# A selective scan with a quantised MLP beside it: the diagonals of B made by GpSimd in the projection and loaded, and the first tile of each scan stage led through idle PSUM banks

**Profile.** One profiled execution on the slowest core, in us unless ns is written; L12 is line 12 of the kernel. 1 busy time (PEld: TensorE's weight loads), 2 busy tenths in 40 slices (PEclk: granted clock), 3 DMA queues, 4 the chain that ended last, 5 costly groups with the idle time before them and its releaser, 6 DMA issues. The chain is left out here.

```text
span 3086.9 us, 64202 instructions; the slowest of 8 cores (3064.5 to 3086.9 us)
## 1 busy us (share of the span) xinstructions
PE 2040.5 (66%) x23758; PEld 1347.7 (44%) x23758; DVE 2615.4 (85%) x2663; ACT 2290.4 (74%) x3135; POOL 1806.9 (59%) x1553
## 2 busy tenths in 40 slices
PE   1223389997899735666666676664676676577777
PEld 1122255554444425555555565553343333344443
DVE  6988857665888779998998999897999999998984
ACT  6978855554555547899889889985888888688882
POOL 6989821111444453334434533415999999889983
PEclk9999999999999856686776667676888989888988
DMA  5668644446433210100100010005211110222222
GB/s 205 240 195 258 213 147 148 137 137 219 160 131 118 107 38 20 37 20 20 34 23 20 19 38 20 20 2 98 84 35 26 26 38 24 62 83 72 68 85 91
DMA packets 114313, 271.32 MB, mean 88 GB/s; under 512 B 35056, under 2 KB 39440, under 8 KB 111952
## 3 DMA queue, kind: packets, MB, share of 16 engines
q1 hardware_dynamic: 101264, 222.29, 22.4%
q0 software_dynamic: 12736, 44.83, 4.7%
HBM read 186.35 MB, written 80.74 MB: 87 GB/s over the span
## 5 line engine op out<-in xcount | busy, mean ns | idle before, releaser
L1656 DVE TENSOR_TENSOR_SCAN s_hb<-s_ab,h_sb,s_psu 128x896 f32<-128x896 f32 (+1 forms) x512 | 820.5, 1662 | 63.1 <-PE s_psu L1442 47.5
L1227 DVE SCALAR_TENSOR_TENSOR pf_E<-pf_E,pf_psu 128x1344 f32<-128x1344 f32 x512 | 776.2, 1552 | 92.0 <-PE pf_psu L1110 44.3
L1697 POOL TENSOR_TENSOR s_hcb<-s_hb,s_Crep 128x896 bf16<-128x896 f32 (+1 forms) x512 | 766.1, 1529 | 46.2 <-DVE s_hb L1656 43.7
L1170 ACT ACTIVATE pf_E<-pf_D,A_sb 128x1344 f32<-128x1344 f32 x512 | 705.1, 1424 | 92.4 <-DVE pf_E L1227 88.5
L1110 PE MATMUL pf_psu<-pf_Bd,pf_dxT 128*128 128x64 bf16 x10752 | 540.9, 220 | 290.1 <-DVE pf_E L1227 285.6
L1110 PEld LDWEIGHTS pf_psu<-pf_Bd,pf_dxT 128*128 128x128 bf16 x10752 | 484.2, 115 | 365.7 <-issue 363.9
L1617 ACT ACTIVATE s_ab<-s_dt,A_sb 128x896 f32<-128x896 f32 (+1 forms) x512 | 439.1, 871 | 43.5 <-DVE s_hb L1656 41.8
L1180 POOL TENSOR_SCALAR pf_dt<-pf_dt 128x512 f32<-128x512 f32 x96 | 127.2, 1325 | 470.4 <-ACT pf_dt L1135 468.9
L1442 PE MATMUL s_psu<-s_Bd,s_dxT 128*128 128x64 bf16 x5632 | 278.5, 203 | 185.5 <-DVE s_hb L1656 172.9
L1442 PEld LDWEIGHTS s_psu<-s_Bd,s_dxT 128*128 128x128 bf16 x5632 | 237.7, 104 | 332.8 <-issue 312.9
L1452 PE MATMUL s_psy<-s_hcb,eye_sb 128*128 128x512 bf16 (+1 forms) x768 | 267.1, 414 | 33.4 <-POOL s_hcb L1697 32.0
(11 more groups left out here) (149 smaller groups left out, 3930.0 us busy)
## 6 DMA issues: line engine op xcount, KB each, us to landing
w_xl<-x_pre SPq DMA_DIRECT2D x42, 512.0 KB, 5.5
sxc<-c_xc SPq DMA_DIRECT2D x48, 448.0 KB, 2.5
pf_xct<-sxc SPq DMA_DIRECT2D x16, 1344.0 KB, 6.1
w_x<-wg SPq DMA_DIRECT2D x22, 512.0 KB, 4.8
w_xl<-x_own SPq DMA_DIRECT2D x22, 512.0 KB, 5.3
w_x<-wu SPq DMA_DIRECT2D x22, 512.0 KB, 3.8
w_x<-wdn SPq DMA_DIRECT2D x16, 512.0 KB, 4.8
f_wl<-inwT POOLq DMA_DIRECT2D x16, 512.0 KB, 5.0
```

The costliest lines, as they stand in the source:

```text
L1170: act.activation(out=Eb[k % 4][:], in_=Db[et % 2][:, t0:t0 + CW], func=AF.Exp, scale=A_sb[:, col:col + 1])._wait_ge(b_cs.sem, et + 1).then ...
L1227: v.scalar_tensor_tensor(Eb[k % 4][:], Eb[k % 4][:], 1.0, ps_u[k % 2][:, 0:CW], ALU.mult, ALU.mult, accum_out=acc[:, col, c:c + 1])._wait_ ...
L1656: v.tensor_tensor_scan(hb[k % 4][:, 0:width(w)], ab[k % 4][:, 0:width(w)], ps_u[k % 2][:, 0:width(w)], h0_sb[:, col:col + 1], ALU.mult, AL ...
L1697: pool.tensor_tensor(hcb[k % 4][:, 0:wd], hb[k % 4][:, 0:wd], Crep[:, n, 0:wd], ALU.mult)._wait_ge(s_h.sem, k + 1).then_inc(s_hc.up())
```

**Old kernel.**

| | us |
|---|---|
| time before, median of 3 (lowest to highest) | 3086.84 (3086.34 to 3089.39) |
| the profiled execution's own time | 3088.75 |
| its span, core 3 (the slowest) | 3086.9 |
| spans of the odd cores 1, 3, 5, 7 | 3084.4, 3086.9, 3082.1, 3083.1 |
| spans of the even cores 0, 2, 4, 6 | 3071.4, 3064.5, 3066.5, 3067.6 |
| core 3: VectorE busy | 2615.4 (85%) |
| core 3: ScalarE busy | 2290.4 (74%) |
| core 3: TensorE busy | 2040.5 (66%) |
| core 3: GpSimd busy | 1806.9 (59%) |

**Computes.**

```python
xn = _layernorm(x)                                   # (4, 4096, 1024)
x = x + _L0_attn_ref(xn, ...) + _L0_ffn_ref(xn, ...)

# _L0_attn_ref: D_MODEL 1024, D_INNER 2048, D_STATE 16, DT_RANK 64
x = _rmsnorm(resid, norm_w)
skip = x @ skip_w.T
x = silu(_causal_depthwise_conv(x @ in_w.T, conv_w, conv_b))   # 4 taps
A = -exp(A_log)
delta = softplus(x @ wd1.T @ wd2.T + wd2_b)
Bm = x @ wb.T
Cm = x @ wc.T
# per token t, channel e, state n:
h = exp(delta[t, e] * A[e, n]) * h + (delta[t, e] * x[t, e]) * Bm[t, n]
y[t, e] = sum_n h[e, n] * Cm[t, n]
y = ((y + x * W_D) * silu(skip)) @ out_w.T
return resid + y

# _L0_ffn_ref: every operand quantised in blocks of 16 to FP4 and back, I = 2816
h = silu(fp4_linear(x, w_gate)) * fp4_linear(x, w_up)
return fp4_linear(h, w_down)
```

**Modification.** The projection now turns each group's B with TensorE, GpSimd makes that group's diagonals during the next group's units, and SyncE stores them to DRAM (`sBd`). The last group's diagonals are made in the next stage: on odd cores by GpSimd in channel tiles 1 to 4 of the prefix, on even cores ahead of GpSimd's products of the scan. The prefix and the scan load their diagonals from `sBd`, in four parts by state; VectorE makes none. At the scan's chunk boundaries the loads are queued as the old diagonals come free.

For the first channel tile of the prefix the work is split in two halves of the tokens: delta goes through the two product banks (`ps_u`) instead of the one small bank, VectorE takes the clamp and the rounded product, and GpSimd makes the other product and the low part by halves. The second half's transposes run behind the first products (steps 7 to 9). In the scan's first tile VectorE makes the product and the low part, through the banks of `ps_u`.

```diff
 # project
+                def store_diagonals(sp, g):
+                    nt, a0 = groups[g][2], groups[g][3] // 128
+                    sp.wait_ge(c_dg.sem, NS * (g + 1))
+                    sp.dma_start(out=sBd[:, :, a0:a0 + nt, :].rearrange("p n a k -> p n (a k)"),
+                                 in_=dg[g % 2][:, :, 0:nt * 64]).then_inc(st_d.up(16), 16)
...
-                for s in st_x + [st_b] + stored:
+                store_diagonals(sp, NG - 2)
+                for s in st_x + [st_b, st_d] + stored:
...
+                def turn_b(pe, n, g):
+                    pe.wait_ge(c_dl.sem, 2 * g + 1)
+                    for j in range(groups[g][2]):
+                        mi = pe.transpose(spare(n, g)[:, 32 * j:32 * j + 32], bcb[DTR:, j * 128:(j + 1) * 128],
+                                          eye_sb[DTR:DTR + 2 * NS, DTR:DTR + 2 * NS])
+                    return mi
...
+                def diagonal(pool, g, i):
+                    nt = groups[g][2]
...
+                    pool.tensor_tensor(dg[g % 2][:, i, 0:nt * 64].rearrange("p (j k) -> p j k", k=64),
+                                       eye2_sb[:].unsqueeze(1).broadcast_to((128, nt, 64)),
+                                       bt_sb[:, 0:nt, i].unsqueeze(-1).broadcast_to((128, nt, 64)),
+                                       ALU.mult)._wait_ge(c_be.sem, g + 1).then_inc(c_dg.up())
...
+                    g, i = (n - 3) // ET - 1, (n - 3) % ET
+                    if 0 <= g < NG - 1:
+                        diagonal(pool, g, i)
+                for i in range(NS - 3, NS):
+                    diagonal(pool, NG - 2, i)
...
+    def load_diagonals(sp, Bd, q, a0, nt, b0, b1, sem):
+        for h in range(2):
+            j0, j1 = (b0 + 1 - h) // 2, (b1 + 1 - h) // 2
             for r in range(2):
...
+                sp.dma_start(out=Bd[64 * r:64 * r + 64, 4 * q:4 * q + 4, h, j0:j1, :].rearrange(
+                    "p n j k -> p n (j k)"), in_=sBd[64 * h:64 * h + 64, 4 * q:4 * q + 4, a0 + j0:a0 + j1, :].rearrange(
+                        "p n j k -> p n (j k)")).then_inc(sem.up(16), 16)
...
 # prefix_state
-                d_sync(sp)
...
+                for c in range(2):
+                    sp.dma_start(out=xct[:, c * CW:(c + 1) * CW], in_=sxc[0:128, c * CW:(c + 1) * CW]).then_inc(
+                        b_ld.up(16), 16)
+                for c in range(2):
+                    for q in range(4):
+                        load_diagonals(sp, Bd, q, 0, NB // 2, c * NB // 2, (c + 1) * NB // 2, b_be if c else b_bd[q])
...
-                    if et == 0 and n == 0:
-                        pe.wait_ge(b_bd.sem, (t0 + CW) // 64)
-                    if g == 0:
+                    if et == 0:
+                        if c == 0:
+                            pe.wait_ge(b_bd[n // 4].sem, 64)
+                        elif n == 0:
+                            pe.wait_ge(b_be.sem, 256)
...
+                for c in range(2):
+                    cs, bs = slice(c * CW, (c + 1) * CW), slice(c * NB // 2, (c + 1) * NB // 2)
+                    pool.tensor_tensor(xct[:, cs], dtile[:, cs], xct[:, cs], ALU.mult)._wait_ge(
+                        b_hi0.sem, c + 1).then_inc(b_dx.up())
+                    pool.tensor_tensor(hl[:, bs, 1, :], x3[:, bs, :], hl[:, bs, 0, :], ALU.subtract)._wait_ge(
+                        b_dx.sem, 2 * c + 1).then_inc(b_dx.up())
...
-                for tb in range(B1):
-                    diagonal(v, tb)
+                for c in range(2):
+                    d = dtile[:, c * CW:(c + 1) * CW]
+                    v.tensor_scalar(d, d, EXP80, None, ALU.min)._wait_ge(b_ex.sem, c + 1).then_inc(b_mn0.up())
+                for c in range(2):
+                    bs = slice(c * NB // 2, (c + 1) * NB // 2)
+                    v.wait_ge(b_ld.sem, 32)
+                    v.tensor_tensor(hl[:, bs, 0, :], dtile[:].rearrange("p (a t) -> p a t", t=64)[:, bs, :],
+                                    xct[:].rearrange("p (a t) -> p a t", t=64)[:, bs, :], ALU.mult)._wait_ge(
+                                        b_ex.sem, 3 + c).then_inc(b_hi0.up())
...
-                        if et == 0 and g < NS - 2:
-                            for tb in range(B1 + g * (NB - B1) // (NS - 2), B1 + (g + 1) * (NB - B1) // (NS - 2)):
-                                diagonal(v, tb)
...
 # scan_own
-                d_sync(sp)
                 load_x(sp, 0)
                 for q in range(4):
+                    load_B(sp, 0, q)
                     load_C(sp, 0, q)
                 load_skip_weights(sp, 0)
                 load_xr(sp, 0)
                 load_x(sp, 1)
+                if late:
+                    for q in range(4):
+                        store_late(sp, late, q, rows[:, 4 * q:4 * q + 4, :], d_dg, d_st)
+                    sp.wait_ge(d_st.sem, 64)
...
                         for q in range(4):
+                            sp.wait_ge(s_u.sem, NS * w + 4 * (q + 1))
+                            load_B(sp, w + 1, q)
                             sp.wait_ge(s_hc.sem, NS * w + 4 * (q + 1))
                             load_C(sp, w + 1, q)
...
-                d_vector(v)
-                for n in range(NS):
-                    diagonal(v, 0, n)
+                wd = width(0)
+                v.wait_ge(s_ld[0].sem, 16)
+                v.tensor_tensor(dxt[:, 0:wd], dtile[0][:, 0:wd], xct[0][:, 0:wd], ALU.mult)._wait_ge(
+                    s_ex.sem, 2).then_inc(s_dx0.up())
+                v.wait_ge(s_dx0.sem, 1)
+                v.tensor_tensor(hl[:, 0:wd // 64, 1, :], dxt[:, 0:wd].rearrange("p (a t) -> p a t", t=64),
+                                hl[:, 0:wd // 64, 0, :], ALU.subtract)._wait_ge(s_hi.sem, 1).then_inc(s_dx0.up())
...
-                    if n == NS - 1 and w % ET == ET - 1 and w + 1 < U:
-                        for m in range(NS):
-                            diagonal(v, w // ET + 1, m)
...
-                product(pool, 0)
-                low_term(pool, 0)
+                if late:
+                    for i in range(NS):
+                        late_diagonal(pool, late, i, rows[:, i, :], d_dg)
```

More of the change, by code:

```diff
@@ L810, in project @@
         tap = sb("c3_tap", [128, 3])
+        dg = [sb(f"c3_dg{j}", [128, NS, 7 * 64], BF16) for j in range(2)]
         ps_x = [ps(f"c3_psx{j}", [128, 2 * CH]) for j in range(3)]
@@ L823, in project, with spare @@
         st_b = Sem(nc, "c_st_b")
+        c_e2 = Sem(nc, "c_dve_eye2")
+        c_bt = Sem(nc, "c_pe_bt")
+        c_be = Sem(nc, "c_act_bt")
+        c_dg = Sem(nc, "c_pool_diag")
+        st_d = Sem(nc, "c_st_diag")
+        turn_at = {ET * (g + 1) + 4: g for g in range(NG - 1)}
+        def spare(n, g):
+            return ps_x[n % 3][:, GM:GM + 16 * groups[g][2]].bitcast(BF16)
         def gsize(n):
@@ L927, in take, with take_b @@
                         c_dl.up())
+                def take_b(act, n, g):
+                    if g > 0:
+                        act.wait_ge(c_dg.sem, NS * g)
+                    nt = groups[g][2]
+                    act.activation(out=bt_sb[:, 0:nt, :],
+                                   in_=spare(n, g).rearrange("p (j m) -> p j m", m=2 * NS)[:, :, 0:NS],
+                                   func=AF.Copy).then_inc(c_be.up())
                 for n in range(NU + 3):
@@ L978, in _ @@
                         c_xc.sem, n + 1).then_inc(c_xb.up())
[L984 to L993, removed]
-            for r in range(2):
[L995 to L1014, removed]
@@ new lines, in late_diagonal, with store_late @@
+    def late_diagonal(pool, group, i, row, sem):
+        nt = group[2]
+        pool.tensor_tensor(row.rearrange("p (j k) -> p j k", k=64),
+                           eye2_sb[:].unsqueeze(1).broadcast_to((128, nt, 64)),
+                           bt_sb[:, 0:nt, i].unsqueeze(-1).broadcast_to((128, nt, 64)),
+                           ALU.mult).then_inc(sem.up())
+    def store_late(sp, group, q, rows, ready, sem):
+        nt, a0 = group[2], group[3] // 128
+        sp.wait_ge(ready.sem, 4 * (q + 1))
+        sp.dma_start(out=sBd[:, 4 * q:4 * q + 4, a0:a0 + nt, :].rearrange("p n j k -> p n (j k)"),
+                     in_=rows).then_inc(sem.up(16), 16)
@@ L1036, in prefix_state @@
         onescol = ps_k[:, 0:1]
[L1037 to L1040, removed]
+        rows = [sb(f"pf_row{j}", [128, 4, 64 * late[2]], BF16) for j in range(2)]
+        HP = P // 2
+        halves = [[(c * CW + b0, min(CH, CW - b0)) for b0 in range(0, CW, CH)] for c in range(2)]
+        pieces0 = halves[0] + halves[1]
         pt = ps_t[:].bitcast(BF16)
@@ L1046, in prefix_state @@
         b_k = Sem(nc, "b_dve_const")
-        b_bd = Sem(nc, "b_dve_bd")
+        b_bd = [Sem(nc, f"s_ld_bd{q}") for q in range(4)]
+        b_be = Sem(nc, "b_ld_bd")
+        d_dg = Sem(nc, "d_pool_diag")
+        d_st = Sem(nc, "d_st_diag")
+        b_mn0 = Sem(nc, "b_dve_min")
+        b_hi0 = Sem(nc, "b_dve_hi")
         b_dx = Sem(nc, "b_pool_dx")
@@ L1073, in _, with first_delta @@
```

(120 more changed lines are left out.)

135 lines of the change are left out of this document (82 added, 53 removed).

**Outcome.** The kernel now needs 0.58% less time.

The changed kernel took 3072.24 us (median of 5 runs, 3068.26 to 3123.42) against 3089.06 us before (5 runs, 3086.34 to 3095.93); the ratio is 0.9942 with a 95% interval of 0.9929 to 0.9956. In the profiled execution (3073.41 us) core 1 ends last, at 3071.9 us; the odd cores end at 3062.8 to 3071.9 us and the even ones at 3057.1 to 3061.2 us.

The account below looks back on a forecast made before the run. Even cores were to end last, at 3066 us after a net gain of about 6; odd cores, with prefix gain 33, scan start loss 14 and boundary gain 10, would net about 30, to 3057. Predicted 3066 us, range 3045 to 3086.

Parts of the forecast that it names:

- The direction: Whole kernel: faster than before, chance 0.75; within 0.2% 0.14; slower 0.11.
- Which core ends last: Whole kernel: odd cores gain about 30 us, to 3057; even cores about 6, to 3066, and end last.
- The prefix: Odd cores: earlier first product and no diagonals on VectorE, less later projection and load waits; gain about 33 us.
- the first product would come 20 us after the opening: Odd cores, prefix start: first product about 20 us after the stage opens, instead of 52 us.
- the loads run at 200 to 250 GB/s: Odd cores, prefix start: 11 MB of diagonals load at an estimated 200 to 250 GB/s.
- the opening comes 7 us later: Odd cores, projection end: last diagonals, 1.3 MB, are stored after its last tile; estimated cost 7 us.
- the second half of the first tile: Odd cores, prefix: this half waits for the diagonals' loads; no separate size given, about 33 us of gain left.
- The scan start: Odd: first scan can come 18 us earlier, but diagonals queued before tokens lose about 14; even: 14 lost, projection included.
- The boundaries: Scan chunk boundaries: odd cores gain 10 of 12.92 us; even cores lose two of 20.79, minus some 10 each in waits.
- The rival: Diagonals load near 130 GB/s: prefix gains under 5 us, each scan start loses 28, about 3100 us; slower 0.11.
- GpSimd's diagonals in the projection: Projection: no cost named for GpSimd making diagonals; only the late store of the last ones, 7 us on odd cores.

**Why the prediction was right or wrong.**

**The main cause.** VectorE no longer makes the diagonals of B: 20 of 1.2 us between the products of the prefix's first tile and 16 at each chunk boundary of the scan. With the diagonals made by GpSimd and loaded, and the first tiles led as before, the time was 0.9941 of that before (0.9897 to 0.9986), as with the whole change (0.9942, 0.9929 to 0.9956); the prefix of the odd cores went from 1014.5 us to 990.3 us with it, and to 988.8 us with the whole change. The new way of the first tiles brings almost nothing, because at the stage starts the loads of the diagonals delay others that are needed sooner: with those others put earlier in the queue, in a run for each stage, the prefix shrank by a further 10.0 us and the start of the scan by 16 to 17 us.

**The direction, the time and the range were right**: 3066 us forecast, 3072.24 us measured, range 3045 to 3086 us. Several terms were off and partly cancelled, and the time came from the wrong kind of core, so that it lies within 7 us of the forecast is in part luck.

**Which core ends last was wrong.** The forecast had the odd cores at 3057 us and the even ones last; the odd cores still end last (core 1, 3071.9 us). They gained 16.6 us where about 30 were expected, the even ones 9.6 where about 6 were.

**The prefix was the largest mis-sized term.** Counted from its opening, the forecast was a gain of about 40 us (33 net of a projection that ends 7 us later); 25.7 us were measured. (The forecast took 21 diagonals to stand between the products; one of them ran in the wait ahead of the first.) That the first product would come 20 us after the opening (23.5 us), that the loads run at 200 to 250 GB/s (207 to 232 once they flow) and that the opening comes 7 us later (7.0 us, 1.7 of them in the projection itself) held. The step that failed was the list of what waits for those loads: the second half of the first tile was counted (its sum leaves about 17 us for it: 32 us and 25 us gained, 40 kept), which waited only 2.12 us on core 3, and the second tile's x was not. It is issued behind all diagonals on the same queue, landed 16.5 us after its issue, and made VectorE wait 13.30 us. In all, VectorE's waits from the first product to the prefix's end grew from 73.7 to 96.8 us (means of the odd cores); what is left beside the 13.30 us are many waits of under 3 us, whose causes were not tested. With that one load put between the two halves of the diagonals the prefix shrank by another 10.0 us, to 978.8 us, and the time to 0.9922 of that before. The Trainium skill, "DMA: Bandwidth & Descriptors", section on queues, rings and completion order, says that on each DMA engine the descriptors of one queue are consumed in ring order; the trace fits that, since the same load for later tiles, with no diagonals ahead of it, landed 6.9 us after its issue (median, core 1).

**The scan start was right in kind, half right in size.** The first scan did come earlier, as forecast (18 us): on core 3 it stood 12.6 us behind the prefix's end instead of 31.3 us. Up to the first gate, which is VectorE's last product of the stage's first tile, forecast was a loss of 14 us on the odd cores, because 3.7 MB of diagonals stand ahead of the skip's tokens; it was 6.4 us. For the even cores 14 us were forecast for the projection and the scan start together; it was 22.0 us (3.3 + 18.7). That the loss comes from the place in the queue is shown: with the tokens, the skip's weights and the second tile's x moved behind the first quarter, the way from the prefix's end to the first gate fell from 80.5 to 64.5 us, below the 74.1 us of the kernel before; on the even cores it fell from 92.7 us behind the projection's last tap to 75.7 us (74.0 us before).

**The boundaries gave half of the forecast on the odd cores and half as much again on the even ones.** The odd cores have 4.3 us behind the first gate, of 12.2 to 13.7 us of diagonals, where 10 were forecast: on core 3 TensorE waited 6.45 us for the third quarter of the new diagonals, and VectorE stood 5.97 us behind it. TensorE's last product with the old third quarter had started at 2639.1 us, but the new quarter's loads went out from 2647.4 to 2655.9 us, behind the second quarters of the diagonals and of C on the one queue (core 3); no run changed that order. The even cores have 31.6 us behind the first gate, with two boundaries, where 20 were forecast: about four fifths of the 19.5 to 20.8 us of diagonals at each.

**The rival did not come.** The forecast's way to about 3100 us was that the diagonals load no faster than the copies of C, near 130 GB/s; in the prefix they ran at 207 to 232 GB/s in rows of 1280 and 1408 bytes.

**GpSimd's diagonals in the projection cost little**, as the forecast assumed in leaving them out: on core 3 GpSimd's busy time from 780 to 1076 us, within the projection, rose from 130.06 to 184.88 us, VectorE's stayed (252.52 and 252.27 us), and the last tap ends 1.7 us later on the mean of the odd cores.

**What to carry to other kernels.**

When work is turned into a load, price the queue and not only the load: list, in the order of issue, everything behind it that some engine waits for, and put each load where its first reader needs it; here two changes of order, each tried by itself, were worth 10 us in the prefix (of which the odd cores kept 3.4 us at their end) and 16 to 17 us at the scan start; the two together were not tried. Shortening the compute chain at the start of a stage was worth 1.5 us or nothing here, and is worth nothing wherever a later wait in the same tile ends with a load that lands when it did. Where two kinds of core share a launch, carry the sum for both to the end, since the gain counts only as far as the slower kind gained.

**What the runs showed of the hardware that was not expected.**

GpSimd's product of 128x896 f32 in the scan's first tile took 10.40 us on core 3 in the kernel before, with VectorE's diagonals beside it, and 2.07 us with the diagonals gone and the tile otherwise led as before. GpSimd on core 3 in the kernel before:

```profile
2107.29 10.40 POOL L1673 TENSOR_TENSOR s_dxt<-s_dt,s_xct 128x896 f32<-128x896 f32 x1 [90.72 <-ACT s_dt L1543]
```

and in the kernel with the diagonals alone:

```profile
2084.33 2.07 POOL L1730 TENSOR_TENSOR s_dxt<-s_dt,s_xct 128x896 f32<-128x896 f32 x1 [88.36 <-ACT s_dt L1611]
```

VectorE's diagonals, which read two operands from SBUF, ran beside it at 1.08 to 1.09 us each. On cores 2, 4 and 6 of the same execution it went the other way: GpSimd's product took 2.69 to 2.70 us beside the same diagonals, and of these the longest took 2.95 to 2.96 us, at a median of 1.08 us. GpSimd and VectorE on core 2 in the kernel before:

```profile
1314.68 2.69 POOL L1673 TENSOR_TENSOR s_dxt<-s_dt,s_xct 128x896 f32<-128x896 f32 x1 [18.39 <-ACT s_dt L1543]
```

```profile
1309.35 19.68 DVE L1624 TENSOR_TENSOR s_Bd<-s_eye,sd_bt 128x896 bf16<-128x896 bf16 x16 [8.10 <-ACT sd_bt L1006]
```

On core 0 and the odd cores the product took 10.40 to 12.72 us. The Trainium skill, "SBUF — State Buffer", section "SBUF: two separate sides", describes a port pair that VectorE and GpSimd share and that one of them holds for a whole instruction, also for a VectorE operation with two SBUF inputs against a GpSimd operation that reads SBUF. The trace fits that: one of the two is held up much more than the other, and which one differs by core. It does not show the lock itself. In the prefix, where VectorE's diagonals read one of their operands from PSUM, the two ran side by side: GpSimd's products of 128x2688 that overlap them on core 3 took 5.84 us each in the kernel before, and 5.86 and 5.84 us with the diagonals gone.

```profile
1098.04 5.84 POOL L1185 TENSOR_TENSOR pf_hl<-pf_dt,pf_xct 128x2688 bf16<-128x2688 f32 x1 [2.56 <-ACT pf_dt L1140]
```

The copies of C to 128 partitions, in rows of 1792 bytes, kept the DMA engines of core 3 at 0.76 to 1.01 busy and moved 109 to 139 GB/s in the kernel before (2097 to 2127 us); the diagonals, in shorter rows of 1280 and 1408 bytes, filled them at 207 to 232 GB/s. Here the row length did not order the rates. That every partition reads the same rows of DRAM is one difference that stays; no run took it away, so the cause is not shown.
